# Nine of 64 gathers of a group made by TensorE in three passes of 396-wide products, with two buffers of node sums

### What does this kernel compute?

```python
h = (x @ W).reshape(n, H, C)                       # H * C = 128
a_s = jnp.einsum('nhc,hc->nh', h, att_src)
a_d = jnp.einsum('nhc,hc->nh', h, att_dst)
e = jax.nn.leaky_relu(a_s[src] + a_d[dst], 0.2)    # one score per edge and head
m = jax.ops.segment_max(e, dst, num_segments=n)
p = jnp.exp(e - m[dst])
denom = jax.ops.segment_sum(p, dst, num_segments=n)
alpha = p / (denom[dst] + 1e-16)
out = jax.ops.segment_sum(h[src] * alpha[:, :, None], dst, num_segments=n)
```

### What does the change do?

Nine steps of each group are made by TensorE in place of six, three at a time in three passes over the 25 node tiles: 75 units a group, each a one-hot of 384 columns and three products. The three bf16 parts of the table are the moving side of one product, 3 x (128 + H) columns wide, so that each part has sums of its own, and VectorE adds the three together in `take_aided` after each pass (ScalarE copied them before). Scores and coefficients share a bank of PSUM, which makes room. There are 12 buffers of one-hots in place of 5, and the units are dealt out anew over the chain of scores, the blocks and the gap after them. Even and odd steps add to two buffers of node sums, so that an addition waits for the last but one; the buffers are added together in the stage between layers. To make room, the f32 table lies in the work area between layers only and is read back from DRAM near the end of a layer that has self loops.

```diff
@@ -45,11 +45,18 @@
 BLOCKS = -(-REAL_STEPS // U)
 PER_BANK = 3
 BLOCK_BANKS = -(-U // PER_BANK)
-AIDED = 6
+AIDED = 9
+HOTS = 12
+CHAIN_HOTS = (6, 2, 4)
+PART_HOTS = (5, 4, 4, 6, 6, 6, 7, 7)
+PART_DVE = (3, 2, 2, 3, 3, 3, 3, 3)
+GAP_HOTS = (12, 6)
+TAKEN_IN = (3, 7)
 MIDDLE = NODE_TILES * P // 2
-HOTS = 5
-AHEAD_HOTS = 5
-PART_HOTS = (3, 2, 3, 2, 3, 2, 3, 2)
+AHEAD_HOTS = sum(CHAIN_HOTS)
+PASSES = AIDED // PER_BANK
+UNITS = PASSES * NODE_TILES
+WIDE_HOT = PER_BANK * P
 MASKS = ("keep", "reset_ahead", "reset_back", "nostart", "closed_ahead", "closed_back", "cap", "end")
 BLK = 5
 LAST_ROW = (NODE_TILES - 1) * (F + 8)
...
@@ -200,11 +209,13 @@
     m.lane = m.arena[:, at:at + 4 * P]
     at += 4 * P
     words = NODE_TILES * W // 2
-    m.thirds = [m.arena[:, at + i * words:at + (i + 1) * words].bitcast(BF16).rearrange("p (j f) -> p j f", f=W) for i in range(3)]
+    m.all_thirds = m.arena[:, at:at + 3 * words].bitcast(BF16).rearrange("p (t j f) -> p t j f", t=3, f=W)
+    m.thirds = [m.all_thirds[:, i] for i in range(3)]
     at += 3 * words
     words = AIDED * P // 2
     m.aid_rows = [m.arena[:, at + h * words:at + (h + 1) * words].bitcast(F16) for h in range(2)]
     at += 2 * words
+    words = WIDE_HOT // 2
     m.aid_far = [m.arena[:, at + h * words:at + (h + 1) * words].bitcast(F16) for h in range(2)]
     at += 2 * words
     m.aid_hot = [m.arena[:, at + h * words:at + (h + 1) * words].bitcast(BF16) for h in range(HOTS)]
...
@@ -1210,23 +1224,24 @@
     C = F // H
     HL = H // 2
     wide = H * GROUP
-    ps_score, ps_coef = m.ps[0][:, 0:512], m.ps[0][:, 512:1024]
-    ps_rows = [m.ps[1][0:4, i * P:(i + 1) * P] for i in (0, 0, 1)]
-    ps_back = [m.ps[1][:, 2 * P + i * 4:2 * P + i * 4 + 4] for i in range(3)]
-    ps_drop = m.ps[1][:, 2 * P + 16:2 * P + 16 + H]
-    counted = m.ps[1][:, 3 * P:4 * P]
-    ps_aid = [m.ps[3][:, t // PER_BANK * 512 + t % PER_BANK * W:][:, 0:F + H] for t in range(AIDED)]
+    ps_score = ps_coef = m.psum[:, 0:512]
+    bank = m.psum[:, 512:1024]
+    ps_rows = [bank[0:4, i * P:(i + 1) * P] for i in (0, 0, 1)]
+    ps_back = [bank[:, 2 * P + i * 4:2 * P + i * 4 + 4] for i in range(3)]
+    ps_drop = bank[:, 2 * P + 16:2 * P + 16 + H]
+    counted = bank[:, 3 * P:4 * P]
+    aid_banks = m.psum[:, 5 * 512:8 * 512].rearrange("p (k c) -> p k c", c=512)
     SPREAD, AHEAD, BACK = range(3)
     names = ("masks_in_0", "masks_in_1", "spread_in_0", "spread_in_1", "spread_scanned", "spread_turned", "spread_carried",
              "spread_back", "columns_taken", "scores_turned", "scores_taken", "maxima_scanned", "maxima_turned", "maxima_carried",
              "maxima_back", "maxima_known", "drop_known", "drop_clipped", "ratio_known", "exponents_known", "own_known", "own_masked",
              "exp_done", "own_done", "coefs_turned", "tails_done", "messages_done", "onehot_done", "product_done", "sum_done",
              "group_scored", "cleared", "aid_rows_in_0", "aid_rows_in_1", "far_known", "aid_hot_act", "aid_hot_dve", "hot_used", "aid_taken",
-             "dve_step")
+             "table_back", "dve_step")
     ph, (masks_in0, masks_in1, spread_in0, spread_in1, spread_scanned, spread_turned, spread_carried, spread_back, columns_taken,
          scores_turned, scores_taken, maxima_scanned, maxima_turned, maxima_carried, maxima_back, maxima_known, drop_known, drop_clipped,
          ratio_known, exponents, own_known, own_masked, exp_done, own_done, coefs_turned, tails, messages, hot, product, summed,
-         group_scored, cleared, aid_rows_in0, aid_rows_in1, far_known, hot_act, hot_dve, hot_used, aid_taken, dve_step) = phase(nc, *names)
+         group_scored, cleared, aid_rows_in0, aid_rows_in1, far_known, hot_act, hot_dve, hot_used, aid_taken, table_back, dve_step) = phase(nc, *names)
     masks_in, spread_in = (masks_in0, masks_in1), (spread_in0, spread_in1)
     aid_rows_in = (aid_rows_in0, aid_rows_in1)
     rows_in = [ph.semaphore(f"rows_in_{b}") for b in range(SLOTS // U)]
...
@@ -1253,37 +1268,41 @@
         return min(lo + min((s % U // PER_BANK + 1) * PER_BANK, U), REAL_STEPS)
 
     def sum_slot(s):
-        bank = 3 + s % U // PER_BANK
-        at = bank % 2 * 512 + s % U % PER_BANK * W
-        return m.ps[bank // 2][:, at:at + W]
+        at = (2 + s % U // PER_BANK) * 512 + s % U % PER_BANK * W
+        return m.psum[:, at:at + W]
 
     by_dve = set()
     part_of = []
-    for n in PART_HOTS:
+    for n, own in zip(PART_HOTS, PART_DVE):
         lo = part_of[-1][-1] + 1 if part_of else AHEAD_HOTS
         part_of.append(range(lo, lo + n))
-        by_dve.add(part_of[-1][-1])
-
-    def made_by_dve(g, hi):
-        return hi % 2 == 1 if g == 0 else hi in by_dve
-
-    def made(g, hi):
-        return sum(made_by_dve(k, h) == made_by_dve(g, hi) for k in range(g + 1) for h in range(NODE_TILES if k < g else hi + 1))
-
-    def hot_of(g, hi):
-        return m.aid_hot[(g * NODE_TILES + hi) % HOTS]
-
-    def wait_for_hot(eng, g, hi):
-        n = g * NODE_TILES + hi
+        by_dve.update(part_of[-1][n - own:])
+    in_gap = range(UNITS - sum(GAP_HOTS), UNITS)
+
+    def made_by_dve(g, u):
+        return u % 2 == 1 if g == 0 else u in by_dve
+
+    def made(g, u):
+        return sum(made_by_dve(k, v) == made_by_dve(g, u) for k in range(g + 1) for v in range(UNITS if k < g else u + 1))
+
+    def hot_of(g, u):
+        return m.aid_hot[(g * UNITS + u) % HOTS]
+
+    def rows_of(g, u):
+        return m.aid_rows[g % 2][:, u // NODE_TILES * WIDE_HOT:(u // NODE_TILES + 1) * WIDE_HOT]
+
+    def wait_for_hot(eng, g, u):
+        n = g * UNITS + u
         if n >= HOTS:
             eng.wait_ge(hot_used, n - HOTS + 1)
-        if n == g * NODE_TILES or g == 0 or hi in by_dve:
+        if u == 0 or g == 0 or u in by_dve:
             eng.wait_ge(aid_rows_in[g % 2], 16 * (g // 2 + 1))
 
-    def hot_on_dve(dve, g, hi):
-        wait_for_hot(dve, g, hi)
+    def hot_on_dve(dve, g, u):
+        wait_for_hot(dve, g, u)
+        hi = u % NODE_TILES
         odd = lambda view: view.rearrange("p (a e) -> p a e", a=3)
-        dve.tensor_scalar(odd(hot_of(g, hi)), odd(m.aid_rows[g % 2]), m.tile_low[:, hi:hi + 1], None, ALU.is_equal).then_inc(hot_dve, 1)
+        dve.tensor_scalar(odd(hot_of(g, u)), odd(rows_of(g, u)), m.tile_low[:, hi:hi + 1], None, ALU.is_equal).then_inc(hot_dve, 1)
 
     def halves(view):
         return view.rearrange("p (o s) -> p o s", o=2)
...
@@ -1370,27 +1390,26 @@
                 act.wait_ge(coefs_turned, g + 1)
                 act.copy(slots(g * GROUP, GROUP)[:, :, F:W], ps_coef.rearrange("p (h s) -> p s h", s=GROUP)).then_inc(tails, 1)
                 if g + 1 < GROUPS:
-                    for hi in range(AHEAD_HOTS, NODE_TILES):
-                        if hi not in by_dve:
-                            hot_on_act(g + 1, hi)
-                    take_aided(g + 1)
+                    for u in range(AHEAD_HOTS, UNITS):
+                        if u not in by_dve:
+                            hot_on_act(g + 1, u)
                 if g + 2 < GROUPS:
-                    for hi in range(AHEAD_HOTS):
-                        hot_on_act(g + 2, hi)
+                    for u in range(CHAIN_HOTS[0]):
+                        hot_on_act(g + 2, u)
 
         @block.tensor
         def _(pe):
-            def aid(g, his):
+            def aid(g, units):
                 if g >= GROUPS:
                     return
-                for hi in his:
-                    pe.wait_ge(hot_dve if made_by_dve(g, hi) else hot_act, made(g, hi))
-                    if hi == 0 and g:
-                        pe.wait_ge(aid_taken, g * (AIDED // PER_BANK))
-                    for part, third in enumerate(m.thirds):
-                        for k in range(AIDED):
-                            mm = pe.matmul(ps_aid[k], hot_of(g, hi)[:, k * P:(k + 1) * P], third[:, hi, 0:F + H],
-                                           start=(hi == 0 and part == 0 and k % PER_BANK == 0), stop=(hi == NODE_TILES - 1 and part == 2 and k % PER_BANK == PER_BANK - 1))
+                for u in units:
+                    n, hi = divmod(u, NODE_TILES)
+                    pe.wait_ge(hot_dve if made_by_dve(g, u) else hot_act, made(g, u))
+                    if hi == 0 and g * PASSES + n:
+                        pe.wait_ge(aid_taken, g * PASSES + n)
+                    for k in range(PER_BANK):
+                        mm = pe.matmul(aid_banks[:, k, 0:3 * (F + H)], hot_of(g, u)[:, k * P:(k + 1) * P], m.all_thirds[:, :, hi, 0:F + H],
+                                       start=(hi == 0), stop=(hi == NODE_TILES - 1))
                     mm.then_inc(hot_used, 1)
 
             def turn_spread(g):
...
@@ -1408,16 +1427,16 @@
                 for q in range(HL):
                     t = pe.transpose(ps_score[:, q * P:(q + 1) * P], m.lane[:, q * P:(q + 1) * P], m.ident[:])
                 t.then_inc(scores_turned, 1)
-                aid(g + 1, range(0, 2))
+                aid(g + 1, range(0, CHAIN_HOTS[0]))
 
```

(96 more changed lines are left out.)

15 lines of the change are left out of this document (9 added, 6 removed).

### What did one profiled run look like?

How to read it: one execution, slowest core, us unless ns; L and a number is a source line. 1 busy time by engine, 2 the same in 40 slices (tenths; PEclk the granted TensorE clock), 3 DMA queues, 4 the chain that set the end, 5 groups by cost and what they waited for, 6 DMA issues and landing times. The chain is left out here.

```text
span 6136.5 us, 85891 instructions
## 1 busy us (share of the span) xinstructions
PE 3512.8 (57%) x27906; PEld 2763.4 (45%) x27906; DVE 3299.4 (54%) x10004; ACT 1820.1 (30%) x3256; POOL 2235.0 (36%) x2347
## 2 busy tenths in 40 slices
PE   2888867515655655652366566566523656656574
PEld 1333343305555555552255455455413555555463
DVE  6998933504544545474154555555732445454467
ACT  1766610103322323221222232232212223232231
POOL 3000002173454454504345445444053544545510
PEclk7999988757777777775577777777656777777786
DMA  2111114221121121201112111111021211212200
GB/s 73 62 71 57 57 75 165 87 59 37 41 46 44 46 46 44 45 5 46 37 43 46 43 46 45 45 44 42 4 51 34 46 44 45 46 44 46 48 22 11
DMA packets 121290, 296.89 MB, mean 48 GB/s; under 512 B 44868, under 2 KB 68540, under 8 KB 117280
## 3 DMA queue, kind: packets, MB, share of 16 engines
q0 software_dynamic: 74976, 155.58, 11.4%
q1 hardware_dynamic: 45888, 136.13, 6.7%
HBM read 238.16 MB, written 53.38 MB: 48 GB/s over the span
## 5 line engine op out<-in xcount | busy, mean ns | idle before, releaser
L1299 POOL DMA_INDIRECT work<-table,lane_src x2184 | 2071.7, 949 | 2119.2 <-PE psum L1448 1133.4
L1392 PE MATMUL psum<-work 128*128 128x132 bf16 (+1 forms) x17550 | 1675.7, 258 | 1278.3 <-issue 1263.3
L1392 PEld LDWEIGHTS psum<-work 128*128 128x128 bf16 x17550 | 1412.8, 116 | 1503.5 <-issue 1475.3
L1587 DVE TENSOR_TENSOR node_sums<-node_sums,psum 128x136 f32 x2418 | 716.0, 296 | 1103.1 <-DMA work<-in_src,step_edge_tile 265.5
L1333 ACT ACTIVATE work<-work,middle_node_number 128x768 f16<-128x768 f16 x651 | 604.7, 929 | 1874.6 <-remote 745.6
L1448 PE MATMUL psum<-work 128*128 128x136 f32 x4836 | 845.3, 340 | 177.5 <-DVE work L1573 142.5
L1448 PEld LDWEIGHTS psum<-work 128*128 128x128 f32 x4836 | 790.1, 245 | 203.4 <-issue 184.7
L1286 DVE TENSOR_SCALAR work<-work,node_number_middle 128x768 bf16<-128x768 f16 x324 | 136.1, 421 | 949.4 <-remote 487.0
L1336 ACT ACTIVATE work<-work 128x768 bf16<-128x768 f16 x651 | 548.6, 843 | 20.6
L686 PE MATMUL psum<-work 128*128 128x448 f16 x2100 | 464.2, 360 | 57.7 <-DVE node_table L680 45.5
L715 DVE TENSOR_SCALAR work<-work 128x400 f16<-128x400 f16 x1568 | 455.1, 309 | 0.0
(11 more groups left out here) (343 smaller groups left out, 2476.6 us busy)
## 6 DMA issues: line engine op xcount, KB each, us to landing
counts<-work SPq DMA_DIRECT2D x14, 2800.0 KB
work<-counts SPq DMA_DIRECT2D x14, 2800.0 KB
work<-table,lane_src POOLq DMA_INDIRECT x2184
work<-spread SPq DMA_DIRECT2D x78, 256.0 KB
work<-masks SPq DMA_DIRECT2D x78, 128.0 KB
work<-source_rows SPq DMA_DIRECT2D x39, 192.0 KB
spread<-node_table SPq DMA_DIRECT2D x4, 896.0 KB
table<-node_table SPq DMA_DIRECT2D x10, 330.0 KB
```

The costliest lines, as they stand in the source:

```text
L1299: pool.indirect_dma_start(m.ring[:, s % SLOTS, 0:F + H], None, m.d_table[H], bass.IndirectOffsetOnAxis(ap=m.src[:, s:s + 1], axis=0)).then ...
L1392: mm = pe.matmul(ps_aid[k], hot_of(g, hi)[:, k * P:(k + 1) * P], third[:, hi, 0:F + H], start=(hi == 0 and part == 0 and k % PER_BANK == 0 ...
L1587: dve.tensor_tensor(to, to, sum_slot(s), ALU.add).then_inc(summed, 1)
```

### What were the times without the change?

| | before |
|---|---|
| time, median of 3 runs | 6138.24 us (6136.1 to 6138.8) |
| profiled execution's own time | 6138.24 us |
| span of its profile | 6136.5 us, mean granted TensorE clock 0.751 |
| TensorE matmul busy | 3512.8 us (57%), 27906 instructions |
| VectorE busy | 3299.4 us (54%) |
| GpSimd busy | 2235.0 us (36%), of it 2071.7 us in 2184 gathers |
| ScalarE busy | 1820.1 us (30%) |

### Faster or slower?

New time over old: 1.040, so slower.

The changed kernel takes 6383.05 us (median of 8 runs, 6365.94 to 6405.94), against 6138.52 us for the kernel before on the same chip (8 runs, 6135.78 to 6143.15): ratio 1.040, 95% interval 1.038 to 1.042. The forecast was 5445 us. The profiled execution has a span of 6367.2 us, the one before 6136.5 us.

What follows compares the result with a forecast made beforehand. The number of matmuls beside gathers was taken to set the pace, with gathers of 83 us a group as new floor and a 90 us period: 6138 - 668 - 45 + 20 = 5445 us, range 5240 to 5800.

Steps and rivals of the forecast that it cites:

- the length of a group: Full group of 64 steps in the attention layers: its period was to fall from 111.5 us to 90 us.
- late aided products: In a group: named with score chain and gathers as not overlapping perfectly, hence a 90 us period; no size of its own.
- The 21 us a group that were hoped for: Gathering groups of the attention layers: 21 us x 10.6 groups x 3 layers = 668 us saved.
- 5.5 matmuls per us: TensorE beside gathers, against 8.2 without: 600 matmuls a group take 109 us, 373 after the change 68 us.
- The floor of 83 us a group: GpSimd's gathers in a group: three gathers go, 3.7 us, and the remaining 55 take about 83 us, the new floor.
- The 45 us that the starts of the layers were to give: Layer starts: fewer starved products and six fewer gathers give 45 us.
- 4.5 were forecast: VectorE in a group: three added combinations of partial sums cost 4.5 us.
- some 7 were forecast: VectorE in a group: wins some 7 us where its sums no longer wait for each other.
- The rival that the prediction named: TensorE's clock stays at half level under three-times-wider products: 117 us a group, 6300 us in all; slower given 0.04.

### Why was the prediction wrong?

**The main cause of the slowdown is the place of the third pass.** Nine aided steps need 75 units of a one-hot and three products; 57 stand in the chain of scores and the blocks, 18 behind the last block, ahead of the next group's scores. This stretch behind the blocks, the tail, went from 12.7 to 22.6 us a group, 354 us in all, more than the whole loss of 231 us. With these 18 units moved into the blocks, the ratio to the kernel before fell from 1.040 to 1.006, the tail to 15.6 us, and the blocks took 82.9 us, where they had taken 82.7. The prediction's step that failed is the length of a group: from 111.5 us it was to fall to 90 us. In the mean of the groups with gathers it rose from 113 to 120 us. It named "late aided products" as one reason why a group would take 90 us and not the 83 us of its gathers, but gave them no term of their own; they cost 10 us a group, and that alone turned the sign.

**The 21 us a group that were hoped for weren't there, as the number of matmuls did not set the pace.** The prediction took 5.5 matmuls per us beside gathers for a property of TensorE, so that 373 in place of 600 would end in 68 us. With 373 the blocks went from 86.2 to 82.7 us only, and with 54 products more in them they took 82.9. The rate was a result of the stage's length, not its cause. (Nor were the two rates compared like with like: 5.5 per us is of the blocks alone, 8.2 of a whole group; in the blocks without gathers the kernel before ran 488 matmuls in 48.9 us, 10 per us.) What sets the length is the gathers: without most of them the changed kernel's blocks last 43.8 us, with half of them 51.4, with all 82.7 (one execution each for the first two). While a long stretch of gathers is issued back to back, products that cost 0.17 us start 1.4 to 2.1 us apart, and they come in a burst when GpSimd pauses. GpSimd paused, in turn, because it waited for products. A quicker TensorE takes away some of the pauses that it lives on: of the seven in a group's gathers before, 16 us together, three or four are left, 10.5 us together, and two or three stretches of gathers are twice as long. So the blocks end when GpSimd comes to the last of its refills, and not when TensorE could be done. Which resource the two share, no run here shows.

The Trainium skill, "Runtime: NRT & Kernel Launch", section "Instruction fetch mechanics", says that a sequencer streams its instructions in 16 KiB blocks over a DMA queue of its own, mostly hidden. The traces agree that fetching moves little: the queue of 16 KiB packets moved 3.39 MB before and 2.28 MB after, 0.2% of the DMA engines' span each. It isn't what holds TensorE: without gathers the same matmuls ran in blocks of 43.8 us. The Trainium skill, "DMA: Bandwidth & Descriptors", section "SWDGE vs HWDGE vs iDMA", says that GpSimd computes the descriptors of such gathers and writes them to rings in SBUF before an engine moves data; that this is what holds TensorE was not tried.

**The floor of 83 us a group was misread as something that the rest could hide behind.** The sum had a group's gathers run through scores, blocks and tail alike, so that they would last 83 of 90 us. But a slot is refilled only when its product is done, and with nine aided steps the first block of a group has no gathers at all: the first one waits for the products of the second block and starts 11.9 us into the blocks, where it started after 6.8 us before. These 5 us are more than the 3.7 us that three gathers fewer can save. In the changed kernel GpSimd idles 42 us in the mean from one group's gathers to the next (27 before) and gathers for the other 78: 120 us, for a forecast of 90. By stages a mean group is 14.5 + 82.7 + 22.6 = 120 us. The 45 us that the starts of the layers were to give did not come either: the first scores began at 1429.0 us, and at 1426.4 before, and outside the groups the two spans differ by 3 us.

**What was right.** A wide product costs 0.17 us at the full clock (29 in 5.02 us). Each of a group's three combinations costs 1.8 us, 5.4 together, where 4.5 were forecast. Two buffers of sums shorten eight additions from 3.4 to 1.9 us, 12 us a group, where some 7 were forecast. Without gathers the blocks are shorter by 5 us a group (48.8 to 43.8). With six aided steps in two passes, and so no units in the tail, the kernel took 6074.23 us, ratio 0.984: wide products, combinations and two buffers together are a gain, and it is the third pass that turns it into a loss. The rival that the prediction named, TensorE's clock at half level under the wide products, came in places only, where TensorE had been held or idle before: in the tail of 2108 the last 18 products took 6.0 us at a granted clock of 0.52, and at 0.17 us each they would take 3.1 us. Over the whole kernel the granted clock was 0.780, and 0.751 in the one before.

**What fills the tail.** In 12 of 30 groups it is the hold by gathers: TensorE turns a result that VectorE can take only 3.8 us later, in place of 0.4 us, while gathers still run, and the last 18 products follow at half clock. In the other 18 groups it is ScalarE, which makes one-hots 1.06 us apart without a pause and copies the next group's scores only then. With the tail's one-hots made in 0.6 us (their second instruction left out) the ratio was 1.024. The tail shrank by 1.6 us in the mean only, but by 3.8 us, from 22.4 to 18.6, in the groups that ScalarE had limited, while 14 groups in place of 12 fell to the hold, with longer tails. With two passes and no units behind the blocks the tail was 17.0 us, 4 more than before: the turned result was taken 6.1 us after TensorE made it, in place of 0.5, and the last combination, now on VectorE, stands ahead of the copy of the scores. How much of the tail is due to the half clock alone stays open.

### What carries over to other kernels?

Work moved to an idle engine is free only in the stage in which something else is the limit. Ask of every unit where it stands in the order of that engine, and what waits behind it: here the same 54 products cost nothing in the blocks beside gathers and 7 us a group behind them. A rate seen under a limit (5.5 matmuls per us) is not a price; ask whether the engine's neighbours set it, and look for a group of the same kernel that lacks the suspected neighbour. The last but one group of a layer had none, and its blocks took 49 us in place of 86 in the trace of the kernel before. And ask what releases a transfer: three gathers fewer saved nothing here, since the first of a group started 5 us later.

### What was not expected of the hardware?

Indirect gathers issued back to back by GpSimd (one in 1.25 us) hold up TensorE's matmuls, which touch other data: starts 1.4 to 2.1 us apart for a product of 0.17 us, at a granted clock of 0.72 in that stretch and with the DMA engines busy to 22%. VectorE's additions went on at their own pace when they had data: eight took 1.93 us at 2043.15, beside gathers. Gathers cost a group's blocks 39 us in the changed kernel and 37 us in the one before, and half of the gathers 8 us: the hold grows faster than their number. It does not begin with the first gather of a stretch: in the stretch that starts at 2095.95, 27 wide products ran in 4.68 us from 2100.55 on, and the spaced starts come from 2105.89 on.

The stretch of the hold, as a window of the changed kernel:

```profile
2084.00:2095.00 11.00, 2.46 (x6) 0.60 (x6) 0.00 (x0) 2.27 (x4) 6.61 (x7) 0.72 0.22 49
```

VectorE stands idle in it, since it waits for TensorE's products. Recorded times of matmuls can run ahead of what they deliver. These are one block's products and the additions that wait for them:

```profile
2044.43 2.02 PE L1467 MATMUL psum<-work 128*128 128x136 f32 x16
...
2060.82 1.46 DVE L1620 TENSOR_TENSOR node_sums<-node_sums,psum 128x136 f32 x6 [2.33 <-DMA work<-in_src,step_edge_tile]
```

The products are recorded as over at 2046.45, but the semaphore events of the trace count them between 2059.27 and 2060.91, and GpSimd's next gather starts at 2061.16. So the length of the hold is read from those who wait, rather than from TensorE's own rows.
